# Writing out two loops of a fused kernel, and moving waits onto the instructions themselves

**Profile.** The page is one execution under the profiler, slowest core; times in us unless marked ns, Lnnn a source line. Parts: engine busy times, 40 slices in busy tenths (PEclk is TensorE's granted clock), DMA queues, the critical chain, the costliest instruction groups (busy, mean ns, idle before and its releaser), DMA issues.

```text
span 3053.6 us, 59780 instructions
## 1 busy us (share of the span) xinstructions
PE 2485.1 (81%) x18343; PEld 1710.8 (56%) x18343; DVE 2146.8 (70%) x4971; ACT 1740.6 (57%) x4186; POOL 1343.9 (44%) x1203
## 2 busy tenths in 40 slices
PE   4999898998999999598888898888812878878874
PEld 3666666666666666376666676667611333333332
DVE  4666676666766676478888788888722877777775
ACT  2555455554445555166676666667622766767674
POOL 1000010001000010003776776767785777777777
PEclk9999999999999999597887787878856999999898
DMA  2322222222223232001112211111111111111110
GB/s 63 93 78 83 82 75 81 77 79 81 78 75 85 76 86 67 27 19 43 37 38 50 47 30 32 46 38 28 19 30 20 32 44 46 47 39 38 52 26 15
DMA packets 200562, 160.60 MB, mean 53 GB/s; under 512 B 104803, under 2 KB 178602, under 8 KB 200251
## 3 DMA queue, kind: packets, MB, share of 16 engines
q1 hardware_dynamic: 162939, 140.06, 16.7%
q0 software_dynamic: 37312, 16.67, 2.9%
HBM read 96.13 MB, written 74.37 MB: 56 GB/s over the span
## 4 chain that ended last, share of the span: by engine, by line
issue 26%; PE 24%; POOL 20%; DVE 18%; ACT 6%; DMA 5%; POOLq 1%; SPq 1%; DVEq 0%; ACTq 0%
PE PS L560 20%; POOL slots_scratch L1222 15%; DMA out<-OE,IDX 4%; POOL out L1252 4%; DVE TS L1306 3%; PE PS L628 2%; ACT S L968 2%; ACT PR L968 2%; DVE SB_ L1333 2%; DVE mx L1332 2%; DVE SB_ L1330 2%; PE PS L607 1%; DVE QT L1726 1%; DVE QT L1720 1%; DVE QT L1723 1%
## 5 line engine op out<-in xcount | busy, mean ns | idle before, releaser
L1252 POOL DMA_INDIRECT out<-OE,IDX x512 | 537.5, 1050 | 175.1 <-issue 137.5
L1222 POOL DMA_INDIRECT slots_scratch<-ROW,SLOT x432 | 541.5, 1254 | 129.5 <-issue 129.5
L968 ACT ACTIVATE S<-PS,b2c 128x448 f32<-128x448 f32 (+1 forms) x560 | 316.6, 628 | 162.1 <-PE PS L560 162.1
L1306 DVE SCALAR_TENSOR_TENSOR TS<-S,PA 128x448 f32<-128x448 f32 x448 | 268.1, 619 | 124.7 <-ACT S L968 119.9
L1209 POOL COPY XB<-XNt 77x128 f32<-77x128 f32 x96 | 50.7, 529 | 635.0 <-PE PS L560 531.5
L560 PE MATMUL PS<-WQ,XNT 64*119 64x128 f32 x2592 | 302.2, 341 | 19.3
L560 PE MATMUL PS<-H,w2c 64*128 64x224 f32 x2240 | 303.4, 400 | 0.0
L560 PEld LDWEIGHTS PS<-WQ,XNT 64*119 64x119 f32 x2592 | 224.3, 217 | 107.0 <-PE PS L560 70.9
L560 PE MATMUL PS<-HE,W2E 128*64 128x504 f32 x512 | 271.1, 656 | 0.4 <-ACT HE L968 0.4
L1195 POOL TENSOR_TENSOR strs<-st,halfneg 77x8 f32<-77x8 f32 (+1 forms) x25 | 42.1, 1685 | 481.9 <-DVE st L1279 481.9
L560 PE MATMUL PS<-TS,w3c 128*64 128x224 f32 x2240 | 233.3, 355 | 0.0
(11 more groups left out here) (227 smaller groups left out, 5614.4 us busy)
## 6 DMA issues: line engine op xcount, KB each, us to landing
PA<-in_x_pad SPq DMA_DIRECT2D x224, 145.0 KB, 2.9
PB<-in_x_pad SPq DMA_DIRECT2D x224, 116.0 KB, 2.7
R<-slots_scratch SPq DMA_DIRECT2D x129, 133.9 KB
slots_scratch<-zeros SPq DMA_DIRECT2D x96, 178.5 KB, 2.6
X<-h_scratch SPq DMA_DIRECT2D x16, 803.2 KB
out<-ROW SPq DMA_DIRECT2D x16, 803.2 KB
h_scratch<-OT SPq DMA_DIRECT2D x112, 112.0 KB, 1.9
out<-OE,IDX POOLq DMA_INDIRECT x512, 2.2
```

Of the source, the lines that this page charges most:

```text
L968: return nc.scalar.activation(o, i, f, **kw)
L1222: gp.indirect_dma_start(out=slots_d[:, :], out_offset=bass.IndirectOffsetOnAxis(ap=SLOT[par][:, j:j + 1], axis=0), in_=ROW[par][:, j, :], ...
L1252: gp.indirect_dma_start(out=out_rows, out_offset=bass.IndirectOffsetOnAxis(ap=IDX[q][:, k4:k4 + 1], axis=0), in_=OE[q][:, k4, :], in_offse ...
L1306: ve.scalar_tensor_tensor(TS[0:m, c, :].rearrange("p (r w) -> p r w", w=HW), S[0:m, c, :].rearrange("p (r w) -> p r w", w=HW), 1.0, views( ...
```

**Old kernel.**

| what | before |
|---|---|
| median of 3 runs | 3052.91 us |
| profiled execution, its own time | 3055.8 us |
| its span | 3053.6 us, 59780 instructions |
| PE, DVE, ACT, POOL busy | 81%, 70%, 57%, 44% |
| chain that ended last | issue 26%, PE 24%, POOL 20%, DVE 18%, ACT 6%, DMA 5% |
| 100 to 1200 us (layers): PE busy, granted clock | 1017.42 of 1100 us, 0.95 |
| 1250 to 2200 us (attention): PE busy, granted clock | 813.21 of 950 us, 0.80 |
| 2200 to 3053 us (experts): PE busy, granted clock | 569.26 of 853 us, 0.86 |
| tile to tile inside the layers' loop (the chain, 612.13 to 621.95) | 9.82 us |
| packets that carry instructions (queues q8, q14) | 2.65 MB, 1.22 MB |

**Reference program.**

```python
h = _L0_tok_ref(x, ...)          # per image: unfold 3x3, relu(t W1 + b1), sigmoid(. W2 + b2), (t * s) W3 + b3
h = jnp.concatenate([h, _L0_txt_ref(x_txt, pos_S, ...)], axis=1)   # 6 layers: attention without projections, gelu FFN
h = h + _L0_attn_ref(_layernorm(h, axis=-1), ...)   # linear attention: softmax of q and of k, context, output, rmsnorm
h = h + _L0_ffn_ref(_layernorm(h, axis=-1), ...)    # top-1 of 8 experts, capacity 1.25, relu FFN
```

**Modification.** The loops over the layers and over the pairs of batches become Python loops, on all five engines, so every wait in them compares with a constant. Where a wait's value is a constant, the increment of an unused semaphore that stood behind it is left out on TensorE, and in these two stages on GpSimd; the wait is then put on the next instruction of that engine. The experts' loops, and the increments in them, stay.

```diff
@@ half_layers
             step(0, 0, 0, chain=False)
-            with eng.Fori(0, LAYERS - 1) as l:
+            for l in range(LAYERS - 1):
                 for d in (1, 2):
                     step(l, d, d % 2)
@@ all_batches
-            with eng.Fori(0, NB // 2 - 2) as k:
+            for k in range(NB // 2 - 2):
                 for par in range(2):
                     batch(2 * k + 2 + par, par, **kw(k + 1))
@@ sync
-            with sp.Fori(0, LAYERS) as l:
+            for l in range(LAYERS):
                 for n in range(PER_LAYER):
@@ sync
-            with sp.Fori(0, NB // 2 - 2) as k:
+            for k in range(NB // 2 - 2):
                 for d in range(1, 3):
@@ tensor
             def wait_first(s, value):
 
                 pe.wait_ge(s, value)
-                pe.sem_inc(z["passed_pe"], 1)
+                if not isinstance(value, int):
+                    pe.sem_inc(z["passed_pe"], 1)
@@ gpsimd, step
                     pool.wait_ge(z["pv_done"], j + 1)
-                    pool.sem_inc(z["passed_pool"], 1)
```

**Forecast.** TensorE, ScalarE and VectorE taking turns on tiles were taken to bound the layers, and loop restarts to lie on the chain setting the end: 3052.9 less 44 us (22 layers, 22 attention) gives 3009 us, range 2985 to 3030 us.

**Outcome.** Change in run time: -1.6%.

The changed kernel takes 3003.89 us (median of four runs, 2997.54 to 3008.7) against 3052.11 us for the kernel before on the same chip (median of four): a ratio of 0.9839, 95% interval 0.9813 to 0.9864, 48 us less. The two profiled executions lie 58 us apart, 3055.8 and 2997.54 us, ten more than the medians; the rows and stage times of before and after are theirs.

The account below looks back on a forecast made before the run.

Parts of the forecast that it names:

- Layers, four restarts at 5.6 us, 22 us: Layers' loop: each of four restarts costs TensorE's 3.18 us pause plus a slow tile, 5.6 us; written out, 22 us go.
- Attention, five restarts at 4.4 us, 22 us: Attention stage's loop: batches lie 62.74 us apart across a restart, 58.36 us within a pass; written out, 22 us go.
- Nothing for the waits on the instructions: TensorE's waits moved onto its instructions: small savings from the dropped increments, as most hand-overs are already short; counted zero.
- nothing for a straight tile against one in the loop: Layers: a straight tile is no shorter than one inside the loop, 9.90 against 9.82 us; counted zero.
- Experts and instruction fetch, zero: Expert stage keeps its loops, so nothing changes; the longer program costs nothing for fetching, as long straight stretches run without stops.
- The way to slower: Matmul waits hold back early weight loads: 0.5 us on some 110 tiles adds 55 us, near 3064 us; slower: chance 0.04.
- The two prices of a restart: The predicted cost of one loop restart: 5.6 us in the layers, 4.4 us in the attention stage.

**Why the prediction was right, and where its sum was not.**

The main cause of the 48 us is that two engines no longer jump back: TensorE in the layers' loop (four jumps, each a pause of 3.2 to 3.9 us and a slow tile behind it) and VectorE in the attention stage's loop (five jumps, each a pause of 5.3 to 6.3 us). With just these two programs written out and all others left in loops, the layers (from the first softmax subtraction to the last) took 1107.07 us and the attention stage (from GpSimd's first power to the last of its kind) 865.69 us, against 1129.95 and 890.45 us before and 1101.55 and 866.10 us with the whole change.

- *Layers, four restarts at 5.6 us, 22 us.* The four tiles at the restarts took 63.45 us before and take 4 x 9.89 = 39.56 us after: 23.9 us. That TensorE's own jump makes the pause, which was only read from an idle time without a releaser, is shown from both sides: with TensorE alone written out the tiles at the restarts fell to 10.49 to 11.28 us, and with TensorE alone left in its loop they took 18.19 to 18.90 us. That the rest is a slow tile holds too: these tiles had a granted clock of 0.78 to 0.79 before, and of 1.00 with TensorE alone written out. The Trainium skill (Runtime: NRT & Kernel Launch, section Instruction fetch mechanics) says that a taken branch whose target lies outside the two pages of instructions at hand breaks the sequential prefetch and has to wait for its target to be fetched. The pauses agree with that; the fetch itself is not visible in these traces. The Trainium skill (Advanced Engine Details and Errata, section Control Flow Timing) lists about 51 ns for a branch and about 108 ns for a compare and branch; the pauses here are about 30 times the larger of the two and more, and the measurement decides.
- *Attention, five restarts at 4.4 us, 22 us.* The stage took 890.45 us before and 866.10 us after, 24.35 us less. The five steps from batch to batch across a restart, 60.25 to 64.55 us before and 57.85 to 57.93 us after, hold 23.8 us of it; the prediction took its price from one of them, 62.74 us, which lies near their mean of 62.65 us. The prediction did not say whose restart this was. It was VectorE's: with TensorE alone written out the stage stayed at 889.59 us and VectorE still idled 5.51 and 5.72 us at restarts; with VectorE's program alone written out in this stage it fell to 865.69 us. The size is less sure than the cause: with only the layers written out this stage, its program unchanged, took 882.93 us, so the term lies between some 17 and 24 us.
- *Nothing for the waits on the instructions, and nothing for a straight tile against one in the loop.* The first half holds: with the loops written out and every increment put back the kernel took 3007.6 us against 3003.9 us, intervals overlapping, and tiles of 9.89 us in both. The second half is the step that failed. The prediction saw that a straight tile took 9.90 us and one in the loop 9.82 us, and left it at "no shorter"; but written out, some 76 tiles of the loop each became 0.07 us longer, 5.3 us that belong in the sum with a plus. Two pairs of lines from the timelines show the place, the hand-over from ScalarE's third tanh to VectorE's product. Before, inside the loop:

```profile
618.03 1.67 ACT L968 ACTIVATE S<-PS,b2c 128x448 f32<-128x448 f32 x3 [1.29 <-PE PS L560]
...
618.70 0.62 DVE L1306 SCALAR_TENSOR_TENSOR TS<-S,PA 128x448 f32<-128x448 f32 x1 [0.33 <-ACT S L968]
```

After:

```profile
502.89 1.67 ACT L969 ACTIVATE S<-PS,b2c 128x448 f32<-128x448 f32 x3 [1.29 <-PE PS L561]
...
503.63 0.62 DVE L1305 SCALAR_TENSOR_TENSOR TS<-S,PA 128x448 f32<-128x448 f32 x1 [0.25 <-ACT S L969]
```

  From the start of the tanh to the start of the product it is 0.67 us in the loop and 0.74 us written out. That TensorE's program is not the cause is shown: with TensorE alone written out tiles stayed at 9.82 us, and with all but TensorE written out they took 9.89 us. That it is the form of VectorE's wait, a constant in place of a register, is a guess: no run changed that alone, or VectorE's program in the layers alone.
- *Experts and instruction fetch, zero.* From the last of GpSimd's powers to the end, the experts with it, it is 804.34 us before and 803.43 us after, and fewer instruction bytes are moved.
- *The way to slower,* a wait on the matmul that holds back its weight load, at 0.5 us a tile, does not occur: with the loops written out a tile takes 9.89 us with the increments and without them.

Restarts of 23.9 us less 5.3 us for the dearer tiles leave 18.6 us in the layers, and from the first softmax subtraction to the last they became 28.4 us shorter. The rest is TensorE's clock, less some 1 us of smaller differences. Away from the restarts, twenty tiles of the trace of before and twelve of that of after are 0.9 to 2.2 us longer than their neighbours, 26 and 15 us in all; such a tile has a granted clock of 0.69 to 0.93 or lies right behind one that has, and all tiles of the usual length have 1.00. Such tiles lie in every trace of this study, 16 to 19 in each of the others, at places that repeat only in part, also where TensorE does not jump, so that the kernel after had only twelve is taken as luck of the traced run.

The two prices of a restart came out, and so did the jump back as the cause, but that the sum came so close is in part luck. With the dearer tiles counted it would have been 3014 us, ten more than the 3003.9 us measured. Restarts and dearer tiles together make 42 us (23.9 and 23.8 less 5.3) of the 48 us between the medians; the other 6 us are of the size of what the clock moved, and the medians cannot be divided further.

One reading needs care. An idle time without a releaser is not by itself a jump: in the attention stage TensorE shows one ahead of a transpose of QN, which VectorE writes, in nearly every batch, inside passes too. Before:

```profile
1559.82 1.03 PE L843 MATMUL PS<-ident,QN 119*128 119x119 f32 x4 [4.87 <-issue]
```

After, where the wait stands on the instruction itself, the same idle time is put down to VectorE:

```profile
1582.06 1.02 PE L844 MATMUL PS<-ident,QN 119*128 119x119 f32 x4 [4.79 <-DVE QN L1509]
```

It is a wait, and it costs nothing that TensorE's straight program could give back: with TensorE alone written out the stage stayed at 889.59 us.

**What to carry to other kernels.**

Here a loop's jump back cost 3.2 to 3.9 us of TensorE and 5.3 to 6.3 us of VectorE, and at TensorE's jumps the tile became 2.3 to 2.8 us longer than the pause explains, at a granted clock of 0.78 to 0.79. Look for idle time with no releaser that stands at the first instruction of a pass and nowhere else, and let a run with that engine's loop alone written out decide. Only an engine that sets the pace at that place pays: here two of ten loops held nearly all, and the other eight together 0.1 to 1.1 us a restart, so write out those two first. Count the straight form's own price per step as well: a difference of 0.07 us that both forms already show in one trace, times every step, is a term of the sum.

**What the runs showed of the hardware that was not expected.**

- VectorE's pause at a jump in the attention stage (5.3 to 6.3 us) is longer than TensorE's in the layers (3.2 to 3.9 us). In the layers VectorE's own loop left much less to see: with TensorE written out there, a stop of 0.83 to 1.45 us between two products in seven of eight such tiles, which are 0.5 to 1.1 us longer than the usual 9.82 us.
- TensorE's restart in the layers became dearer when the other engines ran straight: a second stop of 0.93 to 2.06 us some 3 to 4 us behind the first, and tiles of 18.19 to 18.90 us in place of 15.50 to 16.32 us. The cause is open.
- With the programs of the engines other than TensorE written out, one hand-over from ScalarE to VectorE became 0.07 us longer, not shorter; what in them does it is open.
